# A query product's rest placed right behind the row maximum in VectorE's half of an attention loop, and norm epsilons moved off VectorE

## The chip, the cores and the metric

The kernel runs on one core of one Trainium2 chip. The metric is the device time of one execution in microseconds (us), shorter is better. The engines are TensorE (PE, and PEld for its weight loads), VectorE (DVE), ScalarE (ACT), GpSimd (POOL) and SyncE (SP), which issues most DMAs.

## What is computed

One block of a vision transformer over 32 images of 112x112, each cut into 49 patches of 16x16x3, so 1568 tokens of width 256. Cut to what matters:

```python
h = patches @ W.T + b                          # embedding
a = layernorm(h)
q, k, v = split(a @ w_attn)                    # 16 heads, two q/k halves each, 8 wide
att = softmax(causal(q k^T / 8))               # 32 score maps of 49x49 per image
att = att[:, :, 0] - lambda_full * att[:, :, 1]
out = att @ v
out = out * rsqrt(mean(out * out) + 1e-5) * gamma * (1 - LAMBDA_INIT)
h = h + out @ w_proj
n = layernorm(h)                               # (n - m) / sqrt(v + 1e-5)
h = h + moe(n) + sigmoid(n @ Wsg) * shared_ffn(n)   # 16 experts, top 2
```

Two norms stand inside the attention stage: the RMS norm of each head's output (`1/sqrt(ms/16 + EPS)`, ms a sum of squares) and the second layer norm (`1/sqrt(v + EPS)`).

## The kernel before, in words

Each engine has a program of its own, written out by hand, and semaphores tie them together. The stages are the embedding with the first norm, the attention, the shared feed-forward, and the routed experts in 40 blocks. The change lies in the attention stage, and the first stage is touched only by one GpSimd memset.

**The loop.** `attention` (line 377) runs over 8 chunks `c` of 4 images, each in 8 halves `k` (half the heads of one image). A list `steps` per engine says what the engine does in a half, in that order. An entry `("half", lag, f)` runs `f` for the half `lag` earlier. An entry `("post", {name: after}, post)` runs once in 4 halves, where `(k - after) % 4 == 0`, for a tile of two images. An entry `("qk", lag, f)` runs where `(k - lag) % 8` is 0, 1, 4 or 5, for the product m = 0, 1, 2 or 3 of the chunk two ahead (c + 2). The engine's queue is strictly in that order, so a step that waits holds all that stands behind it. A *period* below is 4 halves, k = 0 to 3 or 4 to 7.

**A half on each engine.** TensorE: `scores` of the half (L1207, a mask product, and 16 small products L1212), `turn` (transposes, L1221) of the half before, post steps, `weigh` (L1234) of two halves before, and then `qk` where due (six matmuls, L1156). VectorE: `row_sums` (L938), `row_max` (L919), `normalise` (two, L944), `centre` (L926, subtracts the row maximum and gives `Sm`, which `turn` reads), `difference` (L952), with post steps between. ScalarE: `part_1` (L674), `part_0` (L668), the exponential (L718), post steps. GpSimd: `part_2` (L588), issues of the `vx` loads (L555), post steps.

**A qk product.** Each of the four products of a chunk (two for queries, two for keys) is cut into three bf16 parts. TensorE makes it into one PSUM bank (bank 3 for chunks 2 to 7). ScalarE rounds it to part 0. VectorE's `qk_rest` (L873) takes product minus part 0 to `rest`. ScalarE rounds `rest` to part 1, GpSimd subtracts to part 2, and 6 DMAs of SyncE per product stack the parts into `Qs` and `Ks` (L446). Since there is one bank, TensorE's next `qk` waits for the `qk_rest` before it:

```python
need(pe, rest1, 4 * c + m - (isinstance(c, int) and c < 2))      # L1180
```

Products m = 0 and 2 are made at the end of TensorE's half k = 0 and 4, products 1 and 3 at the end of the half right after it. SyncE's stack of chunk c (24 DMAs) begins when the last scores of chunk c - 2 are made, as the buffer is theirs, and `scores` of chunk c waits for it.

**The norms.** For the RMS norm GpSimd squares (L595), VectorE sums (`ms`, L958) and applies scale and epsilon (`ms2`, L961), ScalarE does Ln (L724) and Exp with scale -0.5 (L727), and GpSimd makes a Newton step in four small operations (L536 to L542) and scales the output to `ao` (L546). For the layer norm VectorE does the statistics (`st2`, L973; `mv2`, L978) and adds epsilon (`ve2`, L981), ScalarE does Ln and Exp (L735, L738), VectorE makes a Newton step (`q1`, `q2`, `rs2`; L984, L987, L990) and then `hn2x` (L993), which TensorE transposes (L1254).

VectorE's list before is at L1009:

```python
steps = (("post", {"mv2": 12, "ms": 8, "q1": 13}, post), ("half", 3, row_sums), ("half", 0, row_max),
         ("post", {"ve2": 12, "ms2": 8, "q2": 13}, post), ("half", 3, normalise), ("post", {"rs2": 13}, post), ("half", 0, centre),
         ("post", {"hn2": 13}, post), ("half", 3, difference), ("post", {"aT": 10, "h2": 11}, post),
         ("qk", 1, qk_rest), ("half", 0, early_top2), ("post", {"st2": 11}, post))
```

Of the kernel before, what the change touches and what calls it, by code (L numbers as in the profile page):

```python
# [10 lines left out]
ALU = mybir.AluOpType  # L11
ACT = mybir.ActivationFunctionType
# [69 lines left out]
def build(nc, xt, wt, tb, wa, wp, gam, lam, wg, we, wsh, cst, out):  # L82
    ctx = ExitStack()
    with ctx:
# [15 lines left out]
        class Zone:  # L100
# [82 lines left out]
        pad = ea("pad", [128, ROW])  # L183
        three = ea("three", [128, 2 * HP])

        parts = [ea(f"parts{n}", [128, 4, 3, CHUNK], BF16) for n in range(2)]
# [25 lines left out]
        mv2 = ea("mv2", [TT, 2])  # L212
        ve2 = ea("ve2", [TT, 1])
        ln2 = ea("ln2", [TT, 1])
# [77 lines left out]
        rz_done, on_done, att_done = sem("rz_done"), sem("on_done"), sem("att_done")  # L292
        sq_done, ms_done, ms2_done, ln_done, r0_done = (
            sem(n) for n in ("sq_done", "ms_done", "ms2_done", "ln_done", "r0_done"))
        newton = sem("newton")
        ao_done, ao_turned, aT_hi, aT_lo, projected = (
            sem(n) for n in ("ao_done", "ao_turned", "aT_hi", "aT_lo", "projected"))
        h2_done, st2_done, mv2_done, ve2_done, ln2_done, q0_done = (
            sem(n) for n in ("h2_done", "st2_done", "mv2_done", "ve2_done", "ln2_done", "q0_done"))
        newton2, hn2_done, hn2_turned, h2T_done, h2T_hi, h2T_lo = (  # L300
# [209 lines left out]
        def _(pool):  # L510
# [7 lines left out]
            G.memset(pad[:].bitcast(U32)[:, D:ROW], PADROW).then_inc(pool_init, 1)  # L518
            G.memset(three[:], 3.0).then_inc(pool_init, 1)
            G.memset(woff[:], 0).then_inc(pool_init, 1)  # L520
            G.memset(vst[:].rearrange("p t h (j n) -> p (t h j) n", j=2)[:, :, 16:VJ], 1.0).then_inc(pool_init, 1)
# [10 lines left out]
            def norm_tile(tile, b):  # L532

                a = att[b][:].rearrange("p i h d -> p (i h) d")
                pool.wait_ge(r0_done, tile + 1)
                G.tensor_tensor(nt1[:], r0[:], r0[:], ALU.mult).then_inc(newton, 1)  # L536
                pool.wait_ge(newton, 4 * tile + 1)
                G.tensor_tensor(nt2[:], nt1[:], ms2[:], ALU.mult).then_inc(newton, 1)
                pool.wait_ge(newton, 4 * tile + 2)
                G.tensor_tensor(nt3[:], three[:], nt2[:], ALU.subtract).then_inc(newton, 1)  # L540
                pool.wait_ge(newton, 4 * tile + 3)
                G.tensor_tensor(rr[:], r0[:], nt3[:], ALU.mult).then_inc(newton, 1)  # L542

                pool.wait_ge(newton, 4 * tile + 4)
                need(pool, ao_turned, tile)
                G.tensor_tensor(ao[:].rearrange("p i h d -> p (i h) d"), a,  # L546
                                bc(rr[:].unsqueeze(2), [128, 2 * HP, 16]), ALU.mult).then_inc(ao_done, 1)

            pool.wait_ge(pool_init, 9)

# [74 lines left out]
        def _(act):  # L625
# [94 lines left out]
            def post(what, tile, b, c, k):  # L720
                if what == "L":

                    act.wait_ge(ms2_done, tile + 1)
                    A.activation(lnr[:], ms2[:], ACT.Ln).then_inc(ln_done, 1)  # L724
                    act.wait_ge(ln_done, tile + 1)
                    need(act, newton, 4 * tile)
                    A.activation(r0[:], lnr[:], ACT.Exp, scale=-0.5).then_inc(r0_done, 1)  # L727
# [5 lines left out]
                elif what == "l":  # L733
                    act.wait_ge(ve2_done, tile + 1)
                    A.activation(ln2[:], ve2[:], ACT.Ln).then_inc(ln2_done, 1)  # L735
                    act.wait_ge(ln2_done, tile + 1)
                    need(act, newton2, 3 * tile)
                    A.activation(q0[:], ln2[:], ACT.Exp, scale=-0.5).then_inc(q0_done, 1)  # L738
                elif what == "N":
                    act.wait_ge(hn2_turned, tile + 1)  # L740
                    need(act, h2T_lo, tile)
                    need(act, gated, tile)
                    A.activation(h2T[:].rearrange("p k t -> p (k t)"), bank[6 + b][:, 0:KD * TT], ACT.Copy).then_inc(h2T_done, 1)
                    act.wait_ge(h2T_done, tile + 1)
                    A.activation(hn2T_h[:, :, bass.ds(tile * TT, TT)], h2T[:], ACT.Copy).then_inc(h2T_hi, 1)
                elif what == "G":
                    act.wait_ge(gated, tile + 1)
                    A.activation(logits[:, bass.ds(tile, 1), :].rearrange("p a n -> p (a n)"),
                                 bank[7 - b][0:TT, 0:E + 1], ACT.Copy).then_inc(logit_done, 1)
# [59 lines left out]
        def _(dve):  # L809
# [145 lines left out]
            def post(what, tile, b, c, k):  # L955
                if what == "ms":
                    dve.wait_ge(sq_done, tile + 1)
                    V.tensor_reduce(ms[:], sq[:], AX.X, ALU.add).then_inc(ms_done, 1)  # L958
                elif what == "ms2":
                    dve.wait_ge(ms_done, tile + 1)  # L960
                    V.tensor_scalar(ms2[:], ms[:], 1.0 / 16.0, EPS, ALU.mult, ALU.add).then_inc(ms2_done, 1)  # L961
                elif what == "aT":
# [11 lines left out]
                elif what == "mv2":  # L974
# [3 lines left out]
                    V.bn_aggr(mv2[:], st2[:]).then_inc(mv2_done, 1)  # L978
                elif what == "ve2":
                    dve.wait_ge(mv2_done, tile + 1)  # L980
                    V.tensor_scalar(ve2[:], mv2[:, 1:2], EPS, None, ALU.add).then_inc(ve2_done, 1)  # L981
                elif what == "q1":
                    dve.wait_ge(q0_done, tile + 1)
                    V.tensor_scalar(q1[:], q0[:], ve2[:], q0[:], ALU.mult, ALU.mult).then_inc(newton2, 1)  # L984
                elif what == "q2":
                    dve.wait_ge(newton2, 3 * tile + 1)
                    V.tensor_scalar(q2[:], q1[:], -0.5, 1.5, ALU.mult, ALU.add).then_inc(newton2, 1)  # L987
                elif what == "rs2":
                    dve.wait_ge(newton2, 3 * tile + 2)
                    V.tensor_scalar(rs2[:], q0[:], q2[:], None, ALU.mult).then_inc(newton2, 1)  # L990
                elif what == "hn2":
                    dve.wait_ge(newton2, 3 * tile + 3)
                    V.tensor_scalar(hn2x[:, tile, 0:D], h_of(tile), mv2[:, 0:1], rs2[:],  # L993
                                    ALU.subtract, ALU.mult).then_inc(hn2_done, 1)
# [7 lines left out]
            def early_top2(c, k, cc):  # L1002
# [3 lines left out]
                elif isinstance(c, int) and c == NCHUNK - 1 and k >= 4:  # L1006
                    top2(4 + k)

            steps = (("post", {"mv2": 12, "ms": 8, "q1": 13}, post), ("half", 3, row_sums), ("half", 0, row_max),  # L1009
                     ("post", {"ve2": 12, "ms2": 8, "q2": 13}, post), ("half", 3, normalise), ("post", {"rs2": 13}, post), ("half", 0, centre),  # L1010
                     ("post", {"hn2": 13}, post), ("half", 3, difference), ("post", {"aT": 10, "h2": 11}, post),
                     ("qk", 1, qk_rest), ("half", 0, early_top2), ("post", {"st2": 11}, post))

# [417 lines left out]
```

## Time and profile before

| | |
|---|---|
| median of 3 timed runs | 439.25 us (434.3 to 444.04) |
| the profiled execution | 435.75 us, its span 433.9 us |
| busy in the span | PE 345.2 (80%), PEld 306.0 (71%), DVE 308.2 (71%), ACT 192.4 (44%), POOL 204.8 (47%) |
| mean granted clock of TensorE | 0.936 of full speed |
| chain that ended last | PE 53%, DVE 23%, issue 12%, DMA 5%, POOL 3%, ACT 2% |

A busy share is a mean over stages with different limits. Times in the rows further down are us from the start of the span. In a timeline each line is a start, a duration, the engine, the line of the kernel, the operation, what it writes and reads, and in brackets how long the engine had been idle before it and which instruction's end released it. Durations overlap a little at their ends, since instructions are pipelined; the distance from one start to the next is what an instruction costs its engine.

### The profile page before, as it was taken

Reading aid. Unit: us, or ns where it says so; the run is one execution under the profiler, and the core shown is the slowest. Engines: PE = TensorE matmul, PEld = TensorE weight load, DVE = VectorE, ACT = ScalarE, POOL = GpSimd, SP = SyncE. Lnnn points to the kernel's source line nnn. Section 1 sums busy time; section 2 is a strip of 40 time slices with the busy share of each in tenths; the row PEclk is TensorE's granted clock in tenths of the full one; section 3 lists DMA queues with packets and bytes.
Section 4 is the critical chain, followed back from the end, with each engine's and each line's share of the span. In section 5 each row is a group of like instructions: output and inputs, shape, how many; then the busy total and the mean of one; then the engine's idle time right before and its main releaser. Section 6 shows DMA issues by size and latency. Waiting matters only on the chain.

```text
span 433.9 us, 12058 instructions
## 1 busy us (share of the span) xinstructions
PE 345.2 (80%) x4066; PEld 306.0 (71%) x4067; DVE 308.2 (71%) x1051; ACT 192.4 (44%) x559; POOL 204.8 (47%) x316
## 2 busy tenths in 40 slices
PE   3779997998888888999789848978996687798500
PEld 3779996776777777777567738867996587787400
DVE  2789997678888888887999855875775444454257
ACT  4435554445544444444334341534552555566400
POOL 5423463266745455654774320476860544655500
PEclk9889999999999999998999977989998989999855
DMA  7433557565554536372712008722213323434087
GB/s 262 129 86 79 128 101 156 130 204 105 103 108 88 127 79 139 59 154 46 146 51 74 2 0 312 307 75 67 66 58 97 96 80 115 139 111 139 13 221 223
DMA packets 49462, 50.68 MB, mean 117 GB/s; under 512 B 31210, under 2 KB 41198, under 8 KB 49280
## 3 DMA queue, kind: packets, MB, share of 16 engines
q1 hardware_dynamic: 42496, 34.84, 31.5%
q0 software_dynamic: 6912, 15.13, 11.9%
q8 instruction: 32, 0.52, 0.5%
q14 instruction: 22, 0.18, 0.2%
HBM read 23.59 MB, written 15.34 MB: 90 GB/s over the span
## 4 chain that ended last, share of the span: by engine, by line
PE 53%; DVE 23%; issue 12%; DMA 5%; POOL 3%; ACT 2%; SPq 0%; POOLq 0%; DVEq 0%; ACTq 0%
PE bank L1156 22%; PE bank L1167 6%; PE bank L1234 5%; PE bank L1221 5%; PE bank L1329 4%; PE bank L1212 4%; DMA picked<-by,bx 3%; PE bank L1207 3%; DVE smax L919 2%; PE bank L1352 2%; DVE hn2x L993 2%; DVE Sm L926 2%; DVE h L1146 2%; POOL picked L620 2%; DVE h L1144 1%
## 5 line engine op out<-in xcount | busy, mean ns | idle before, releaser
L718 ACT ACTIVATE PT<-bank 98x512 f32<-98x512 f32 x64 | 38.3, 598 | 66.0 <-PE bank L1221 65.9
L620 POOL DMA_INDIRECT picked<-by,bx x40 | 39.3, 984 | 49.0 <-ACT by L803 29.1
L919 DVE TENSOR_REDUCE smax<-bank 128x8 f32<-128x392 f32 x64 | 34.9, 545 | 24.2 <-PE bank L1212 24.1
L614 POOL DMA_INDIRECT slots_x<-hn2x,slot_u x32 | 36.1, 1130 | 23.6 <-DVE slot_u L1075 14.2
L1234 PE MATMUL bank<-vx,PT 98*64 98x64 f32 x1024 | 44.3, 228 | 1.3 <-DVE att L952 1.3
L1221 PE MATMUL bank<-cs,Sm 128*98 128x128 f32 x256 | 41.6, 286 | 2.3 <-DVE Sm L926 2.3
L1234 PEld LDWEIGHTS bank<-vx,PT 98*64 98x64 f32 x1024 | 35.5, 138 | 10.8 <-issue 9.8
L1123 DVE TENSOR_TENSOR bxT_l<-bank,bxT_h 128x256 fp32r<-128x256 f32 x40 | 17.0, 425 | 32.6 <-ACT bxT_h L786 27.0
L515 POOL TENSOR_TENSOR x_l<-xr,x_h 128x588 fp32r<-128x588 f32 x16 | 23.3, 1460 | 35.7 <-ACT x_h L641 34.8
L555 POOL DMA_DIRECT2D vx<-vst x64 | 34.1, 542 | 11.8 <-PE bank L1234 9.9
L1167 PE MATMUL bank<-wt_h,x_h 128*98 128x256 f32 x96 | 29.2, 304 | 9.4 <-DVE wt_l L813 6.7
L926 DVE TENSOR_TENSOR Sm<-bank,smax 128x392 f32<-128x392 f32 x64 | 35.5, 555 | 0.1
L1156 PE MATMUL bank<-hT_h,wa_h 128*128 128x196 f32 x64 | 19.4, 303 | 13.5 <-DVE rest L873 13.5
L1156 PE MATMUL bank<-we_h,bxT_h 128*128 x80 | 27.2, 340 | 2.6 <-issue 2.6
L1221 PEld LDWEIGHTS bank<-cs,Sm 128*98 128x98 f32 x256 | 25.4, 128 | 5.2 <-DVE Sm L926 2.8
L1167 PE MATMUL bank<-wt_l,x_h 128*98 128x256 f32 x96 | 28.7, 299 | 0.0
L1167 PE MATMUL bank<-wt_h,x_l 128*98 128x256 f32 x96 | 28.6, 298 | 0.0
L1352 PE MATMUL bank<-cs,bx 128*128 128x128 f32 x80 | 16.5, 290 | 13.8 <-issue 8.2
L588 POOL TENSOR_TENSOR parts<-rest,parts 128x196 bf16<-128x196 f32 x24 | 13.4, 558 | 27.6 <-ACT parts L674 27.5
L1212 PEld LDWEIGHTS bank<-Ks,Qs 48*49 48x49 bf16 x1024 | 18.3, 100 | 11.5 <-issue 11.5
L1212 PE MATMUL bank<-Ks,Qs 48*49 48x49 bf16 x1024 | 25.1, 185 | 0.0
L1329 PE MATMUL bank<-wsh_h,hs_h 128*98 128x256 f32 x64 | 18.7, 292 | 7.5 <-DVE h L1098 5.3
(193 smaller groups left out, 1166.4 us busy)
## 6 DMA issues: line engine op xcount, KB each, us to landing
we_raw<-we SPq DMA_DIRECT2D x12, 512.0 KB, 7.2
slots_x<-pad POOLq DMA_DIRECT2D x8, 642.5 KB, 6.6
bx<-slots_x SPq DMA_DIRECT2D x40, 128.5 KB
xr<-xt SPq DMA_DIRECT2D x16, 294.0 KB, 3.1
Qs<-parts SPq DMA_DIRECT2D x96, 49.0 KB
Ks<-parts SPq DMA_DIRECT2D x96, 49.0 KB
vx<-vst POOLq DMA_DIRECT2D x64, 52.1 KB, 3.1
yt<-picked SPq DMA_DIRECT2D x16, 196.0 KB
```

What stands on the lines that cost most here:

```text
L555: G.dma_start(vx[n][49 * j:49 * j + 49, j, 0:HP * VW], vst[r:r + 49, bass.ds(tile, 1), :, :].rearrange("p a b c -> p (a b c)")).then_inc(v ...
L614: G.indirect_dma_start(out=slots_x, out_offset=bass.IndirectOffsetOnAxis(ap=slot_u[:, k, i:i + 1], axis=0), in_=hn2x[:, i, :], in_offset=N ...
L620: G.indirect_dma_start(out=picked, out_offset=bass.IndirectOffsetOnAxis(ap=bx[b % BX][:].bitcast(U32)[:, D:ROW], axis=0), in_=by[b % 4][:] ...
L718: A.activation(PT[b][:].rearrange("p a t -> p (a t)"), bank[2][0:TT, :], ACT.Exp).then_inc(exped, 1)
L919: V.tensor_reduce(smax[b][:], s3, AX.X, ALU.max).then_inc(maxed, 1)
L926: V.tensor_tensor(Sm[b][:].rearrange("p m (j s) -> p (m j) s", j=2), s3, bc(smax[b][:].unsqueeze(2), [128, 8, S]), ALU.subtract).then_inc( ...
L1156: last = T.matmul(out, a, b, start=(3 * m + q == 0), stop=(3 * m + q == n - 1))
L1167: last = T.matmul(bank[6 + b][0:TT, 0:D], lhs, rhs, start=(k == 0 and q == 0), stop=(k == KP - 1 and q == 2))
L1212: last = T.matmul(bank[b][SLOT * jj:SLOT * jj + S, m * S:(m + 1) * S], Qs[cc][r, q, n * S:(n + 1) * S], Ks[cc][r, q, n * S:(n + 1) * S], s ...
L1221: last = T.transpose(bank[2][0:TT, m * 128:(m + 1) * 128], Sm[b][:, m, :], ident)
L1234: last = T.matmul(bank[4 + b][r, m * 2 * VN:(m + 1) * 2 * VN].rearrange("p (j n) -> p j n", j=2), PT[b][:, m, r], vx[n][:, :, h0:h0 + VN], ...
L1329: last = T.matmul(bank[4 + tt // 2][0:TT, tt % 2 * D:tt % 2 * D + D], lhs, rhs, start=(b == 0 and q == 0 and tt % 2 == 0), stop=(b == SB - ...
```

## The change

VectorE's list takes the statistics in another order (`ms` ahead of `mv2`), drops the steps `ve2` and `ms2`, and has `qk_rest` right behind `row_max`, where it stood near the end of the half. The epsilon of both norms goes into the bias of ScalarE's Ln (a new tile `eps`, filled by a GpSimd memset), with the scale 1/16 for the RMS norm. GpSimd makes `ms2` for its own Newton step, as a fifth small operation ahead of the four. VectorE's Newton step is regrouped so that epsilon is added in its first operation. Semaphore counts follow.

```diff
+        eps = ea("eps", [128, 1])
...
-        ve2 = ea("ve2", [TT, 1])
...
+            G.memset(eps[:], EPS).then_inc(pool_init, 1)
...
+                pool.wait_ge(ms_done, tile + 1)
+                G.tensor_scalar(ms2[:], ms[:], 1.0 / 16.0, EPS, ALU.mult, ALU.add).then_inc(newton, 1)
                 pool.wait_ge(r0_done, tile + 1)
                 G.tensor_tensor(nt1[:], r0[:], r0[:], ALU.mult).then_inc(newton, 1)
-                pool.wait_ge(newton, 4 * tile + 1)
+                pool.wait_ge(newton, 5 * tile + 2)
                 G.tensor_tensor(nt2[:], nt1[:], ms2[:], ALU.mult).then_inc(newton, 1)
...
-                    act.wait_ge(ms2_done, tile + 1)
-                    A.activation(lnr[:], ms2[:], ACT.Ln).then_inc(ln_done, 1)
+                    if tile == 0:
+                        act.wait_ge(pool_init, 10)
+                    act.wait_ge(ms_done, tile + 1)
+                    A.activation(lnr[:], ms[:], ACT.Ln, bias=eps[:], scale=1.0 / 16.0).then_inc(ln_done, 1)
...
-                    act.wait_ge(ve2_done, tile + 1)
-                    A.activation(ln2[:], ve2[:], ACT.Ln).then_inc(ln2_done, 1)
+                    act.wait_ge(mv2_done, tile + 1)
+                    A.activation(ln2[:], mv2[:, 1:2], ACT.Ln, bias=eps[0:TT, :]).then_inc(ln2_done, 1)
...
-                elif what == "ms2":
-                    dve.wait_ge(ms_done, tile + 1)
-                    V.tensor_scalar(ms2[:], ms[:], 1.0 / 16.0, EPS, ALU.mult, ALU.add).then_inc(ms2_done, 1)
...
-                elif what == "ve2":
-                    dve.wait_ge(mv2_done, tile + 1)
-                    V.tensor_scalar(ve2[:], mv2[:, 1:2], EPS, None, ALU.add).then_inc(ve2_done, 1)
                 elif what == "q1":
-                    V.tensor_scalar(q1[:], q0[:], ve2[:], q0[:], ALU.mult, ALU.mult).then_inc(newton2, 1)
+                    V.tensor_scalar(q1[:], mv2[:, 1:2], EPS, q0[:], ALU.add, ALU.mult).then_inc(newton2, 1)
                 elif what == "q2":
-                    V.tensor_scalar(q2[:], q1[:], -0.5, 1.5, ALU.mult, ALU.add).then_inc(newton2, 1)
+                    V.tensor_scalar(q2[:], q1[:], -0.5, q0[:], ALU.mult, ALU.mult).then_inc(newton2, 1)
                 elif what == "rs2":
-                    V.tensor_scalar(rs2[:], q0[:], q2[:], None, ALU.mult).then_inc(newton2, 1)
+                    V.tensor_scalar(rs2[:], q2[:], 1.5, q0[:], ALU.add, ALU.mult).then_inc(newton2, 1)
...
-            steps = (("post", {"mv2": 12, "ms": 8, "q1": 13}, post), ("half", 3, row_sums), ("half", 0, row_max),
-                     ("post", {"ve2": 12, "ms2": 8, "q2": 13}, post), ("half", 3, normalise), ("post", {"rs2": 13}, post), ("half", 0, centre),
+            steps = (("post", {"ms": 8, "mv2": 12, "q1": 13}, post), ("half", 3, row_sums), ("half", 0, row_max), ("qk", 1, qk_rest),
+                     ("post", {"q2": 13}, post), ("half", 3, normalise), ("post", {"rs2": 13}, post), ("half", 0, centre),
                      ("post", {"hn2": 13}, post), ("half", 3, difference), ("post", {"aT": 10, "h2": 11}, post),
-                     ("qk", 1, qk_rest), ("half", 0, early_top2), ("post", {"st2": 11}, post))
+                     ("half", 0, early_top2), ("post", {"st2": 11}, post))
```

## Rows read from the trace of the kernel before

**Rows 1.** Windows: us, busy of PE PEld DVE ACT POOL, PEclk, DMA share, GB/s.
```profile
111.86:203.30 91.44, 82.05 (x1394) 67.54 (x1393) 74.32 (x297) 42.53 (x128) 49.95 (x109) 0.98 0.50 103
203.30:242.10 38.80, 35.06 (x651) 27.19 (x648) 37.91 (x173) 16.04 (x48) 23.40 (x46) 1.00 0.37 83
```

**Rows 2.** Waits, 70 to 203 us: us in total, times, longest us.
```profile
PE bank L1156 <- DVE rest L873: 13.5, 12, 1.8
```

**Rows 3.** Timeline of PE over one period and its ends.
```profile
134.31 0.34 PE L1207 MATMUL bank<-mask_bf,sel_bf 128*128 128x392 bf16 x1
...
139.88 0.36 PE L1156 MATMUL bank<-hT_h,wa_h 128*128 128x196 f32 x1 [1.18 <-DVE rest L873]
...
140.64 0.34 PE L1207 MATMUL bank<-mask_bf,sel_bf 128*128 128x392 bf16 x1
...
145.56 0.34 PE L1207 MATMUL bank<-mask_bf,sel_bf 128*128 128x392 bf16 x1
```

**Rows 4.** Timeline of DVE in the same period.
```profile
134.17 0.43 DVE L973 BATCH_NORM_STATS2 st<-h 98x6 f32<-98x256 f32 x1
134.70 0.18 DVE L978 BATCH_NORM_AGGREGATE mv<-st 98x2 f32<-98x6 f32 x1
...
135.11 0.20 DVE L938 RECIPROCAL rz<-bank 128x8 f32<-128x8 f32 x1
...
135.65 0.14 DVE L981 TENSOR_SCALAR ve<-mv 98x1 f32<-98x1 f32 x1
...
135.79 0.23 DVE L944 TENSOR_TENSOR bank<-bank,rz 128x64 f32<-128x64 f32 x1
...
137.55 0.57 DVE L919 TENSOR_REDUCE smax<-bank 128x8 f32<-128x392 f32 x1 [0.27 <-PE bank L1212]
...
138.48 0.56 DVE L926 TENSOR_TENSOR Sm<-bank,smax 128x392 f32<-128x392 f32 x1
138.95 0.41 DVE L993 TENSOR_SCALAR hn2x<-h,mv,rs 98x256 f32<-98x256 f32 x1
...
139.47 0.35 DVE L873 SCALAR_TENSOR_TENSOR rest<-bank,parts 128x196 f32<-128x196 f32 x1
...
141.34 0.57 DVE L919 TENSOR_REDUCE smax<-bank 128x8 f32<-128x392 f32 x1 [1.40 <-PE bank L1212]
```

**Rows 5.** Timeline of ACT in the same period.
```profile
136.66 0.20 ACT L738 ACTIVATE q<-ln 98x1 f32<-98x1 f32 x1
...
137.04 0.33 ACT L668 ACTIVATE parts<-bank 128x196 bf16<-128x196 f32 x1
```

**Rows 6.** Timeline of POOL in the same period.
```profile
136.61 0.22 POOL L536 TENSOR_TENSOR nt<-r 128x16 f32<-128x16 f32 x1 [0.87 <-ACT r L727]
...
140.30 0.56 POOL L588 TENSOR_TENSOR parts<-rest,parts 128x196 bf16<-128x196 f32 x1 [1.10 <-ACT parts L674]
```

**Rows 7.** Groups by line, whole span: busy us, mean ns, idle before.
```profile
L735 ACT ACTIVATE ln<-ve 98x1 f32<-98x1 f32 x16 | 3.0, 188 | 2.3 <-DVE ve L981 2.3
L538 POOL TENSOR_TENSOR nt<-nt,ms 128x16 f32<-128x16 f32 x16 | 3.6, 223 | 1.2
```

**Rows 8.** Timeline of DVE and POOL where `hn2x` took longer (chunk 6).
```profile
218.92 0.93 DVE L993 TENSOR_SCALAR hn2x<-h,mv,rs 98x256 f32<-98x256 f32 x1
...
218.43 1.27 POOL L583 TENSOR_TENSOR wsh_l<-wsh_raw,wsh_h 128x512 fp32r<-128x512 f32 x1
```

**Rows 9.** Timeline of DVE behind the last scores.
```profile
250.59 0.17 DVE L961 TENSOR_SCALAR ms<-ms 128x16 f32<-128x16 f32 x1
251.63 0.27 DVE L984 TENSOR_SCALAR q<-q,ve 98x1 f32<-98x1 f32 x1 [0.86 <-ACT q L738]
```

**Rows 10.** Timeline of SP: the stack of chunk 3.
```profile
109.73 7.89 SPq L446 DMA_DIRECT2D Qs<-parts  x12
117.72 8.57 SPq L446 DMA_DIRECT2D Ks<-parts  x12
```

**Rows 11.** Windows of half a us (columns as in rows 1).
```profile
129.50:130.00 0.50, 0.50 (x19) 0.33 (x17) 0.00 (x0) 0.33 (x1) 0.50 (x2) 1.00 0.03 4
```

More of the change, by code:

```diff
@@ L292, in build @@
         rz_done, on_done, att_done = sem("rz_done"), sem("on_done"), sem("att_done")
-        sq_done, ms_done, ms2_done, ln_done, r0_done = (
-            sem(n) for n in ("sq_done", "ms_done", "ms2_done", "ln_done", "r0_done"))
+        sq_done, ms_done, ln_done, r0_done = (
+            sem(n) for n in ("sq_done", "ms_done", "ln_done", "r0_done"))
         newton = sem("newton")
@@ L297, in build @@
             sem(n) for n in ("ao_done", "ao_turned", "aT_hi", "aT_lo", "projected"))
-        h2_done, st2_done, mv2_done, ve2_done, ln2_done, q0_done = (
-            sem(n) for n in ("h2_done", "st2_done", "mv2_done", "ve2_done", "ln2_done", "q0_done"))
+        h2_done, st2_done, mv2_done, ln2_done, q0_done = (
+            sem(n) for n in ("h2_done", "st2_done", "mv2_done", "ln2_done", "q0_done"))
         newton2, hn2_done, hn2_turned, h2T_done, h2T_hi, h2T_lo = (
@@ L534, in norm_tile @@
                 a = att[b][:].rearrange("p i h d -> p (i h) d")
+                pool.wait_ge(ms_done, tile + 1)
+                G.tensor_scalar(ms2[:], ms[:], 1.0 / 16.0, EPS, ALU.mult, ALU.add).then_inc(newton, 1)
                 pool.wait_ge(r0_done, tile + 1)
                 G.tensor_tensor(nt1[:], r0[:], r0[:], ALU.mult).then_inc(newton, 1)
-                pool.wait_ge(newton, 4 * tile + 1)
+                pool.wait_ge(newton, 5 * tile + 2)
                 G.tensor_tensor(nt2[:], nt1[:], ms2[:], ALU.mult).then_inc(newton, 1)
-                pool.wait_ge(newton, 4 * tile + 2)
+                pool.wait_ge(newton, 5 * tile + 3)
                 G.tensor_tensor(nt3[:], three[:], nt2[:], ALU.subtract).then_inc(newton, 1)
-                pool.wait_ge(newton, 4 * tile + 3)
+                pool.wait_ge(newton, 5 * tile + 4)
                 G.tensor_tensor(rr[:], r0[:], nt3[:], ALU.mult).then_inc(newton, 1)
-                pool.wait_ge(newton, 4 * tile + 4)
+                pool.wait_ge(newton, 5 * tile + 5)
                 need(pool, ao_turned, tile)
@@ L547, in norm_tile @@
                                 bc(rr[:].unsqueeze(2), [128, 2 * HP, 16]), ALU.mult).then_inc(ao_done, 1)
-            pool.wait_ge(pool_init, 9)
+            pool.wait_ge(pool_init, 10)
             def load_vx(n, c):
@@ L721, in post @@
                 if what == "L":
-                    act.wait_ge(ms2_done, tile + 1)
-                    A.activation(lnr[:], ms2[:], ACT.Ln).then_inc(ln_done, 1)
+                    if tile == 0:
+                        act.wait_ge(pool_init, 10)
+                    act.wait_ge(ms_done, tile + 1)
+                    A.activation(lnr[:], ms[:], ACT.Ln, bias=eps[:], scale=1.0 / 16.0).then_inc(ln_done, 1)
                     act.wait_ge(ln_done, tile + 1)
-                    need(act, newton, 4 * tile)
+                    need(act, newton, 5 * tile)
                     A.activation(r0[:], lnr[:], ACT.Exp, scale=-0.5).then_inc(r0_done, 1)
```

## The prediction

> **What bounds the kernel now.** I read the windows first, to find the stage and its fullest engine. The attention loop fills 70 to 242 us of the span, and it has two regimes [rows 1]. From 111.86 to 203.30 us TensorE is busy for 82.05 of 91.44 us and VectorE for 74.32, so TensorE leads and neither is full. From 203.30 to 242.10 us, the last two chunks, which have no query products to make, VectorE is busy for 37.91 of 38.80 us. It alone is the bound there.
>
> Then I read the waits, to see what keeps TensorE from being full in the first regime. One wait dominates: `qk` (L1156) waits for VectorE's `qk_rest` (L873), 12 times, 13.5 us together [rows 2]. The timeline of TensorE shows the pattern. From one first score product of a period (134.31) to the next (145.56) are 11.25 us, and TensorE stands still once, for 1.18 us ahead of the `qk` at 139.88 [rows 3]. Twelve such waits are two per chunk in the six chunks that make products. Nowhere else in this period does the view mark TensorE idle.
>
> VectorE's timeline shows why the wait is there [rows 4]. In half k = 1 the row maximum starts at 137.55, and `qk_rest` only at 139.47, behind the centring (138.48), `hn2x` (138.95) and the difference. TensorE had no work left from 139.88 - 1.18 = 138.70 on. VectorE in its turn waits 0.27 and 1.40 us for scores, and the 1.40 is TensorE's stall handed back: the scores of half 2 stand behind the stalled `qk`.
>
> **The move of the rest.** Behind the row maximum the rest starts at about 137.55 + 0.57 less some 0.08 of overlap (neighbouring instructions overlap so: 138.48 + 0.56 = 139.04, the next starts at 138.95), that is at 138.04, and ends at 138.39. That is 0.31 us before TensorE runs out of work at 138.70, so the wait goes whole. Its input is there: ScalarE's part 0 runs from 137.04 to 137.37 [rows 5], 0.67 us ahead. Product 3 has the same place four halves later. I take all 13.5 us of [rows 2]. Bounds: the first wait falls where fewer steps stand between maximum and rest, and may keep up to half a us; on the other side matmuls without a stop overlap at their ends, by under 0.1 us each time, so 13.0 to 14.5.
>
> What is late next? Without the wait TensorE needs 11.25 - 1.18 = 10.07 us for a period. VectorE needs 11.25 - 0.27 - 1.40 = 9.58, less what the other edits take off it (0.34, below): 9.24. So TensorE becomes the bound, and VectorE keeps 0.83 us of slack per period. Three things stand behind the moved instruction. The centring slides by its 0.27, to 138.75, and ends at 139.31. `turn` reads it after the second product (0.76 us, 139.88 to 140.64, now from 138.70) and the next scores (0.34 for their first product alone), so not before 139.80; 0.5 us are left. `hn2x` slides to 139.22 and meets GpSimd's `part_2`, which follows the rest and comes 0.83 behind it now (139.47 to 140.30, [rows 6]), so from 138.87 on. Where `hn2x` met a GpSimd operation, it lasted 0.93 instead of 0.41 and ended 0.15 after it, 219.85 against 218.43 + 1.27 [rows 8]. With an operation of 0.56 that makes 0.2 to 0.6 us more; I take 0.3, inside the 0.83, so it costs nothing. The row maximum of half 2 may be that much late, which `turn` notices only a half later.
>
> SyncE's stacks come closer together. The one for chunk 3 starts at 109.73, when chunk 1's last scores are made, is issued by 126.29 [rows 10], and its transfers have died down by 129.50 [rows 11]. That is 19.8 us. The chunk starts at 134.31, 24.6 after the release, and two waits less make 22.2. So 2.4 us remain.
>
> **The epsilons.** VectorE loses `ve2` and `ms2`, 135.65 to 135.79: 0.14 us per period. `ms` ahead of `mv2` fills the time in which `mv2` waited for the statistics: they end at 134.60, `mv2` starts at 134.70 instead of overlapping by 0.1, so 0.2 more. Together 0.34 per tile. In the first regime this is slack. In the second VectorE is the bound, and its four periods give 4 x 0.34 = 1.4 us. Behind the last scores the tiles run one after the other and the norm lies on the path. There q1 had waited 0.86 us for ScalarE, whose Ln waited for `ms2`, ended at 250.76 [rows 9]. Reading `ms` it starts some 0.4 earlier (0.17 and the hand-over, and the 0.2 of the order), and the last tile saves its epsilon add with hand-over, 0.2. That is 0.6 us.
>
> What they add: `ms2` on GpSimd, for which the nearest row is a small operation of the same size, 0.223 [rows 7]; I bound it by 0 and the 0.56 of `part_2`. GpSimd waits 0.87 us for ScalarE's r0 right there [rows 6], and the sum `ms` is ready before that, so it is hidden at either end. Without that cover it would delay `ao` by its length, which TensorE asks for two halves later. A bias taken from a tile is shown by no row. ScalarE's Ln costs 0.188 without one [rows 7]; I bound the addition by 0 and by as much again, and take 0, the nearest row. Two Ln stand ahead of q0, so q0, ended at 136.86 [rows 5], comes at worst 0.38 later. Behind it wait q1, the row sums and the maximum, which had 0.27 of idle time ahead of it; the 0.1 left over stays within the 0.31 of the rest. In the tail the worst end costs 0.6 and takes that gain away. The regrouped Newton step has three instructions as before, of 0.14 to 0.27 each; 0 within 0.1 either way. The fill of `eps` is one small GpSimd operation (0 to 0.22) ahead of the first image; 0.
>
> The Trainium skill states in "ScalarE: Activation LUTs", section "What ACT_TABLE_LOAD costs", that each pointer operand of one value per partition adds about 93 ns to an ACTIVATE. As an estimate by that page q0 comes 0.19 later, within the 0.27, and the tail gives 0.3 instead of 0.6, so that the sum would be 15.2 instead of 15.5. No row here shows it.
>
> **Sum.** 13.5 + 1.4 + 0.6 = 15.5 us. The stages behind wait for the attention's end and move up with it. The profiled execution took 435.75 (span 433.9 and 1.85 around it): it becomes 420.2. The timed runs spread by 10 us around a median of 439.25, from which it is 423.7. With the profiled one the two inner of four executions lie around 437.5; I forecast 437.5 - 15.5 = 422.0. Not counted is TensorE's clock, granted at 0.98 of 2.4 GHz in the first regime [rows 1].
>
> **Rivals.** *VectorE becomes the bound.* If `hn2x` and GpSimd lock each other out for long, VectorE's 9.24 pass 10.07. For: [rows 8] show the collision, and after the change it is met in every period with a product and an `hn2x`, nine of twelve. Against: `part_2` lasts 0.56, and VectorE has 0.83 spare. If it cost three times what [rows 8] show, 3 x 0.52 = 1.56, a period would take 10.8, and 9 x 0.73 = 6.6 us would be given back: 428.6. The Trainium skill, "SBUF — State Buffer", section "SBUF: two separate sides", says that VectorE and GpSimd share one port pair as an exclusive lock, which the loser waits for through the whole instruction. By that rule the stall can't outlast the one GpSimd operation, and [rows 8] agree with 0.15 us behind its end.
>
> *The stack lands late.* Its 19.8 us pass 22.2 if the closer traffic slows it by over 2.4. At 3.7 slower, five chunk starts lose 1.3 each, 6.5 us: 428.5. Against: the transfers die down well before the release of the next.
>
> *The wait only changes place.* The centring is late for `turn` by all that the product was early; 0.5 us is not much. If the 1.18 come back whole at `turn`, only 1.4 + 0.6 remain: 435.5, no change that shows. For: [rows 4] leave VectorE full from the maximum to the difference. Against: TensorE runs a product and scores in between.
>
> *Slower.* The rest now stands ahead of the centring, so whatever holds the rest holds the centring, `turn`, and the exponential behind it, which the old order did not. The holder would be part 0 on ScalarE. Today it ends 0.67 us early. If it came later than 138.04 by more than the spare 0.5 plus the 1.18 won, that is 1.7 us, so past 139.7, each period would be longer than before; at 2.2 late in 12 periods 6 us are lost, of which 2.0 come back from the epsilons: 441.5. ScalarE would have to be 2.4 to 2.9 us later than in [rows 5], which bias operands alone cannot do.
>
> **How the numbers follow.** Forecast 0.78; VectorE the bound 0.06; stack late 0.04; wait changes place 0.08; slower 0.04. The time is that of the forecast, 422.0. The range goes from 415 (434.3, the lowest run, less 15.5, and 3.5 more if the collisions of the second regime and the one fall of the clock go too) to 431 (the first two rivals with 2.5 of the spread). About 2 % is what a measurement of this kernel can tell from no change, here under 430.5 against 439.25. Faster holds the forecast and the first two rivals less a little, 0.87; same the third and that remainder, 0.10; slower 0.03, as part of the fourth stays within 2 %.
>
> **What would show it.** In the profile of the changed kernel the wait of `qk` for the rest should be gone or under 2 us, the period about 10.1 us, and TensorE without a marked wait in it. VectorE should still wait for scores, less than 1 us per period. `hn2x` should last 0.5 to 1.0 in periods with products. The second regime should be 1.4 us shorter. The prediction is wrong if `turn` waits for the centring, if scores wait for a stack, if VectorE no longer waits for scores in the first regime, or if ScalarE's part 0 releases the rest.

## The result, and the profile after

The changed kernel takes 421.85 us in the median of 10 runs (419.49 to 429.73), the kernel before 439.14 us in 10 runs (434.3 to 444.04). The ratio is 0.9623, with a 95 % interval of 0.9576 to 0.9671. The forecast was 422.0. The profiled execution took 421.65 us with a span of 419.4, that is 14.1 us and 14.5 us less than before; 15.5 were forecast. The time of 422.0 is met to 0.15 us, and that is luck: the base of 437.5 lay 1.6 below the median of the ten runs, and the medians differ by 17.3 us, 1.8 more than forecast, so that the two errors cancel. The terms of the sum are partly wrong too, as will be seen. Some executions of each kernel show a lower granted clock and take longer, and the ratios here and below compare only the others, so they need not be the quotients of the medians.

The page of the changed kernel: busy time with shares of the span, and the shares of the chain that ended last.

```profile
PE 343.1 (82%) x4066; PEld 304.1 (73%) x4067; DVE 305.3 (73%) x1019; ACT 191.5 (46%) x559; POOL 207.6 (49%) x333
...
PE 55%; DVE 17%; issue 12%; DMA 7%; ACT 3%; POOL 2%; another core or an unknown queue 2%; SPq 2%; POOLq 0%; ACTq 0%; DVEq 0%
```

VectorE's share of the chain went from 23 to 17 %, while its busy time hardly changed. That is what it looks like when an engine does the same work and is waited for less.

Windows of the changed kernel, columns as in [rows 1]: the steady part of the regime with products, and the two last chunks.

```profile
111.00:188.20 77.20, 77.20 (x1348) 64.29 (x1349) 70.99 (x272) 39.97 (x122) 49.33 (x112) 1.00 0.56 118
188.20:227.00 38.80, 35.80 (x656) 27.57 (x652) 37.88 (x167) 16.61 (x48) 24.12 (x50) 1.00 0.36 82
```

TensorE is now busy in all of 77.20 us, where it was busy in 82.05 of 91.44 [rows 1]. In the second window VectorE is still the full engine, 37.88 of 38.80.

The waits of the changed kernel from 60 to 205 us (us in total, times, longest).

```profile
DVE smax L923 <- PE bank L1210: 7.3, 12, 1.3
...
DVE q L982 <- ACT q L742: 4.9, 10, 0.6
...
PE bank L1252 <- DVE hn2x L991: 1.3, 1, 1.3
...
PE bank L1219 <- DVE Sm L930: 1.0, 3, 0.3
...
PE bank L1154 <- DVE rest L877: 0.4, 1, 0.4
```

The 13.5 us in 12 waits of [rows 2] have become 0.4 us in one. `turn` waits for the centring 3 times, 1.0 us together, all in chunk 6 (192.76 to 203.71 us), where the kernel before has such waits too. Of VectorE's 12 waits for scores the 9 before 95 us make up 6.9 of the 7.3 us. The wait for `hn2x` is that for the one of 2.04 us shown further down. New is a wait of VectorE for ScalarE's `q0`, 10 times and about half a us each.

One period on TensorE, and then on VectorE (start, duration, engine, line, operation, idle time before it).

```profile
128.13 0.34 PE L1205 MATMUL bank<-mask_bf,sel_bf 128*128 128x392 bf16 x1
...
132.45 0.36 PE L1154 MATMUL bank<-hT_h,wa_h 128*128 128x196 f32 x1
...
133.21 0.34 PE L1205 MATMUL bank<-mask_bf,sel_bf 128*128 128x392 bf16 x1
...
133.80 0.64 PE L1219 MATMUL bank<-cs,Sm 128*98 128x128 f32 x4
...
138.15 0.34 PE L1205 MATMUL bank<-mask_bf,sel_bf 128*128 128x392 bf16 x1
```

```profile
130.90 0.21 DVE L982 TENSOR_SCALAR q<-mv,q 98x1 f32<-98x1 f32 x1 [0.57 <-ACT q L742]
...
131.38 0.57 DVE L923 TENSOR_REDUCE smax<-bank 128x8 f32<-128x392 f32 x1 [0.15 <-PE bank L1210]
131.86 0.35 DVE L877 SCALAR_TENSOR_TENSOR rest<-bank,parts 128x196 f32<-128x196 f32 x1
...
132.63 0.55 DVE L930 TENSOR_TENSOR Sm<-bank,smax 128x392 f32<-128x392 f32 x1
133.11 0.77 DVE L991 TENSOR_SCALAR hn2x<-h,mv,rs 98x256 f32<-98x256 f32 x1
```

The period is 138.15 - 128.13 = 10.02 us instead of 11.25 [rows 3]; 10.07 was forecast. The second product (132.45) has no idle mark. The rest ends at 132.21, 0.24 us ahead of it (0.31 forecast). The centring ends at 133.18, and `turn` comes at 133.80, so 0.62 are left (0.5 forecast).

Where the 14.5 us of the span are, stretch by stretch (each worked out from the starts of the first score products, of the first shared-expert product on VectorE, and the span):

| stretch | before | after | won | forecast |
|---|---|---|---|---|
| up to the first scores | 70.01 | 70.27 | -0.26 | 0 |
| chunks 0 to 5, with products | 133.29 | 117.93 | 15.36 | 13.5 |
| next three periods of chunks 6 and 7 | 29.95 | 29.38 | 0.57 | 1.0 |
| last period and tail | 26.14 | 26.21 | -0.07 | 0.9 |
| behind the attention | 174.5 | 175.6 | -1.1 | 0 |

Three of the rows need a remark. In the second, the last period of chunk 5 took 12.73 us before, 1.48 more than the 11.25 of the periods ahead of it. The window from 197.5 to 201.0 us in it had a mean granted clock of 0.51, so TensorE was at the lower of its two levels, 1.2 instead of 2.4 GHz, behind 1.5 us with 1.36 busy at 1.00. The changed kernel has 1.00 in the whole of its window above. So 13.9 us of the 15.36 are waits (13.1 that the views mark, and 0.8 that they do not: a period shrank by 1.24 where 1.18 were marked), and 1.5 are a fall of the clock that one profiled execution had and the other had not. Whether such a fall is chance or comes with the waits is not shown. The three kernels of this document in which the whole wait stands (before, experiment 2, and the second kernel of experiment 5) had one, two and three of them in chunks 0 to 5 of their profiles, the ten others none, so a part of the 17.3 us between the medians may be clock.

The row of the last period and tail holds a fall of the clock in the changed kernel, which is taken up under the tail below. The row behind the attention shows nothing: that stage is the same in all kernels here, and it took 171.9 to 181.1 us in the profiles of the experiments.

The second regime on VectorE, and GpSimd beside its first two `hn2x`.

```profile
188.07 0.43 DVE L974 BATCH_NORM_STATS2 st<-h 98x6 f32<-98x256 f32 x1
...
192.62 2.04 DVE L991 TENSOR_SCALAR hn2x<-h,mv,rs 98x256 f32<-98x256 f32 x1
...
203.57 0.80 DVE L991 TENSOR_SCALAR hn2x<-h,mv,rs 98x256 f32<-98x256 f32 x1
...
212.93 0.68 DVE L991 TENSOR_SCALAR hn2x<-h,mv,rs 98x256 f32<-98x256 f32 x1
...
217.45 0.43 DVE L974 BATCH_NORM_STATS2 st<-h 98x6 f32<-98x256 f32 x1
```

```profile
192.35 0.86 POOL L576 DMA_DIRECT2D slots_x<-pad  x1
193.10 1.39 POOL L586 TENSOR_TENSOR wsh_l<-wsh_raw,wsh_h 128x512 fp32r<-128x512 f32 x1
...
202.95 1.26 POOL L586 TENSOR_TENSOR wsh_l<-wsh_raw,wsh_h 128x512 fp32r<-128x512 f32 x1
```

From one statistics instruction of the view to the last are 29.38 us, of which the three `hn2x` take 2.04 + 0.80 + 0.68 = 3.52. Before, the same stretch was 203.17 to 233.11, 29.94 us, with 1.95 + 0.93 + 0.40 = 3.28. Without `hn2x` these are 25.86 and 26.66: the epsilon edits took 0.80 us off VectorE here, and `hn2x` gave 0.24 back.

Groups by line over the whole span: busy us, mean ns, idle before.

```profile
L728 ACT ACTIVATE lnr<-ms,eps 128x16 f32<-128x16 f32 x16 | 4.8, 300 | 2.2 <-DVE ms L962 2.1
...
L739 ACT ACTIVATE ln<-mv,eps 98x1 f32<-98x1 f32 x16 | 4.5, 279 | 2.7 <-DVE mv L979 2.7
...
L537 POOL TENSOR_SCALAR ms<-ms 128x16 f32<-128x16 f32 x16 | 3.1, 196 | 6.3 <-DVE ms L962 5.2
```

Ln with a bias from a tile lasts 279 ns where it lasted 188 without [rows 7], 91 more. GpSimd's `ms2` costs 196 ns.

### The profile page after: what moved, and what is told of

Its sections match the earlier page's. It is cut to its first block, busy times and chain, and to the rows that moved or that the text cites. A ratio compares the mean times of both kernels' runs of the same rounds, so it can differ in the third digit from the quotient of the medians.

```text
span 419.4 us, 12046 instructions
## 1 busy us (share of the span) xinstructions
PE 343.1 (82%) x4066; PEld 304.1 (73%) x4067; DVE 305.3 (73%) x1019; ACT 191.5 (46%) x559; POOL 207.6 (49%) x333
## 4 chain that ended last, share of the span: by engine, by line
PE 55%; DVE 17%; issue 12%; DMA 7%; ACT 3%; POOL 2%; another core or an unknown queue 2%; SPq 2%; POOLq 0%; ACTq 0%; DVEq 0%
PE bank L1154 20%; PE bank L1232 7%; PE bank L1219 7%; PE bank L1165 6%; PE bank L1210 4%; PE bank L1327 3%; DMA picked<-by,bx 3%; PE bank L1205 3%; DVE h L1144 2%; DMA xr<-xt 2%; PE bank L1350 1%; DMA bx<-slots_x 1%; DVE h L1142 1%; POOL picked L623 1%
## 5 line engine op out<-in xcount | busy, mean ns | idle before, releaser
L1165 PEld LDWEIGHTS bank<-wt_h,x_h 128*98 128x98 f32 x96 | 17.1, 179 | 9.9 <-POOL x_l L515 9.9
L1154 PE MATMUL bank<-hn2T_l,wsh_h 128*128 128x392 f32 x64 | 22.5, 351 | 1.0 <-issue 1.0
```

What stands on the lines that cost most here:

```text
L1154: last = T.matmul(out, a, b, start=(3 * m + q == 0), stop=(3 * m + q == n - 1))
L1165: last = T.matmul(bank[6 + b][0:TT, 0:D], lhs, rhs, start=(k == 0 and q == 0), stop=(k == KP - 1 and q == 2))
```

## The experiments

My theory: the gain is the move of the rest alone, the epsilon edits matter only where VectorE is full, and TensorE is the bound of the first regime afterwards. Rivals: the epsilon edits made the room that the move needs; VectorE is the new bound; the time lies in the order of rest and centring. All kernels here do the whole computation; they differ in the order of steps and in where epsilon is added. Each was run beside the kernel before, whose median was 442.56 us beside experiments 1 to 4, 442.45 beside 5 and 6, and 445.93 beside 7. The intervals of the ratios are 1.4 to 4 % wide, so what is shown below is shown mainly by the periods and waits of the profiles.

**1. The move alone, on the kernel before.** The epsilons stay as they were.

```diff
-("half", 3, row_sums), ("half", 0, row_max),
+("half", 3, row_sums), ("half", 0, row_max), ("qk", 1, qk_rest),
...
-                     ("qk", 1, qk_rest), ("half", 0, early_top2), ("post", {"st2": 11}, post))
+                     ("half", 0, early_top2), ("post", {"st2": 11}, post))
```

> The kernel before with qk_rest moved behind the row maximum and nothing else; both epsilons stay where they were. Theory: the move is worth 13.5 to 14 us and the epsilons half a us to 2, so this run takes 423 to 425 us (0.965 of before), with a period of 10.0 to 10.1 us in the first regime. Rival, the epsilons made the room: VectorE with ve2 and ms2 (0.34 us more per period) is the bound, the period is 10.3 us or more, and the time 427 or more.

Measured: 423.47 us (418.39 to 423.78), ratio 0.955 (0.9432 to 0.9667). The steady periods are 10.00 to 10.02 us. One period is 10.8: there the scores of chunk 2 wait for a stack.

```profile
109.32 0.34 PE L1207 MATMUL bank<-mask_bf,sel_bf 128*128 128x392 bf16 x1 [0.72 <-DMA Ks<-parts]
```

So the move needs no room made by the epsilons. The rival with the late stack exists, but cost 0.7 us in one chunk (0.2 in the last kernel of experiment 7) instead of 6.5 in five.

**2. The epsilon edits alone.** The rest goes back to its old place in the changed kernel.

```diff
-("half", 0, row_max), ("qk", 1, qk_rest),
+("half", 0, row_max),
...
-                     ("half", 0, early_top2), ("post", {"st2": 11}, post))
+                     ("qk", 1, qk_rest), ("half", 0, early_top2), ("post", {"st2": 11}, post))
```

> The changed kernel with qk_rest back near the end of the half; only the epsilons are changed. Theory: TensorE still waits for the rest, 12 times and 12.5 to 13.5 us, the period stays near 11.2 us, and the time is 0.5 to 2 us below before (0.996 to 0.999). Rival, the epsilons shorten the way to the rest: the wait falls to 10 us or less and the time by 4 or more.

Measured: 442.12 us (434.68 to 450.27), ratio 0.9958 (0.9883 to 1.0032), period 11.32. The wait is all there (view of the waits):

```profile
PE bank L1154 <- DVE rest L877: 13.9, 12, 1.7
```

The edits are worth no change that this measurement shows. In the profile their three periods of chunks 6 and 7 take 29.38 us as in the changed kernel, so the 0.57 us won there are theirs and not the move's.

**3. The rest behind the centring.** One step later than in the change.

```diff
-("half", 0, row_max), ("qk", 1, qk_rest),
+("half", 0, row_max),
...
-("half", 0, centre),
+("half", 0, centre), ("qk", 1, qk_rest),
```

> The changed kernel with qk_rest behind the centring, so about 0.97 us later in the half (from 131.86 to 132.83 in the changed kernel's trace), 0.8 us too late for TensorE. Theory, the time goes with how late the rest ends: waits of 0.7 to 0.85 us come back in nearly each of 12 periods, 8 to 10 us, so 430 to 432 us, 0.98 of before. Rival, the gain is due to the centring or the exponential being ordered otherwise: the time stays within 2 us of the changed kernel.

Measured: 429.83 us (428.19 to 431.95), ratio 0.9725 (0.9621 to 0.9829), period 10.80.

```profile
PE bank L1154 <- DVE rest L877: 8.4, 12, 1.0
```

The rest starts 1.46 us behind the start of the row maximum where it started 0.48 behind it. Of these 0.98 us the changed kernel had 0.24 to spare, which leaves 0.74; the wait marked in a steady period is 0.72, and the period is 0.78 longer. The place of the rest in the list sets the time, and no other edit is needed to explain it.

**4. The rest ahead of the row maximum.** One step earlier.

```diff
-("half", 0, row_max), ("qk", 1, qk_rest),
+("qk", 1, qk_rest), ("half", 0, row_max),
```

> The changed kernel with qk_rest one place further ahead, in front of the row maximum. Theory, TensorE is the bound of the first regime and the rest is no longer on the path: within 1 us of the changed kernel, the period 10.0 us, the row maximum about 0.15 us later. Rival, the rest is still what ends last: 2 us or more faster. Second rival, VectorE is held by part 0 there: 2 us or more slower.

Measured: 421.66 us (417.28 to 423.3), ratio 0.9514 (0.9404 to 0.9624). The first period falls from 9.63 to 9.01, since the one wait that was left goes too (0.4 us on TensorE's matmul, 0.6 on its weight load). The steady periods stay at 10.01. The rest now waits for ScalarE:

```profile
DVE rest L877 <- ACT parts L671: 3.7, 6, 0.8
```

So TensorE is the bound of the steady periods: an earlier rest gains nothing there, and VectorE's waits of up to 0.8 us cost nothing.

**5. The order of ScalarE's part 0, in both kernels.** Part 0 goes behind the exponential. This tries the rival on the slower side: in the new order whatever holds the rest holds the centring as well.

```diff
-steps = (("qk", 2, part_1), ("qk", 1, part_0), ("half", 1, exp_half),
+steps = (("qk", 2, part_1), ("half", 1, exp_half), ("qk", 1, part_0),
```

In the changed kernel:

> The changed kernel with ScalarE's part 0 behind the exponential of its half instead of ahead of it, so that it ends some 1.0 us after the row maximum. Theory (the forecast's slower rival): VectorE stands at the rest with the centring behind it, twice in each of 12 periods with 0.9 to 1.0 us each; the wait of the next product comes back at 0.7 to 0.8 us and VectorE's period passes TensorE's, so the period is 11 to 12 us and the time 432 to 442. Rival, the new place is safe whatever ScalarE does: within 2 us of the changed kernel.

Measured: 439.29 us (434.81 to 444.97), ratio 1.0025 (0.9925 to 1.0125), period 11.35.

```profile
DVE rest L877 <- ACT parts L671: 20.6, 24, 0.9
...
PE bank L1154 <- DVE rest L877: 8.9, 12, 1.3
...
PE bank L1219 <- DVE Sm L930: 5.5, 11, 0.8
```

The whole gain is gone. The chain stands in these three rows: part 0 holds the rest, the rest holds the product and the centring, and the centring holds `turn`.

In the kernel before:

> The kernel before, with ScalarE's part 0 behind the exponential in the same way. Theory: in the old place the rest comes 1.4 us after the row maximum's end, part 0 is there by then, and the time is that of the kernel before within 2 us. Rival: a later part 0 costs the old order as much as the new one, 8 us or more.

Measured: 445.91 us (438.49 to 451.18), ratio 1.0124 (0.9925 to 1.0322). TensorE's wait for the rest is 14.1 us in 12 times, the rest waits for part 0 only 0.5 us, and periods without a clock fall are 11.25. The median is 3.5 us above that of the kernel before, where 2 were expected, but the interval of the ratio holds 1. The old place was late enough to hide a late part 0; the new place lives on part 0 being early.

**6. The collisions of the second regime.** GpSimd's splits of the shared weights go one half later, away from `hn2x`.

```diff
-SPLIT_AT = ((1, 5), (1, 7), (6, 1), (6, 3), (6, 5), (6, 7))
+SPLIT_AT = ((1, 5), (1, 7), (6, 2), (6, 3), (6, 6), (6, 7))
```

> The changed kernel with two of GpSimd's splits of the shared weights (L586) moved from halves 1 and 5 of chunk 6 to halves 2 and 6, so that they no longer stand beside hn2x. Theory, hn2x and GpSimd lock each other out and that ate the epsilons' gain in the second regime: hn2x in chunk 6 falls from 2.04 and 0.80 us to 0.4 to 0.7, VectorE is the bound there, and the time falls by 1.2 to 2 us. Rival, the long hn2x is hidden or the collision moves to another instruction: within 0.5 us.

Measured: 417.29 us (415.39 to 428.2), ratio 0.9595 (0.9509 to 0.968). VectorE and GpSimd in the same stretch as above:

```profile
187.97 0.43 DVE L974 BATCH_NORM_STATS2 st<-h 98x6 f32<-98x256 f32 x1
...
192.52 0.71 DVE L991 TENSOR_SCALAR hn2x<-h,mv,rs 98x256 f32<-98x256 f32 x1
...
202.13 0.41 DVE L991 TENSOR_SCALAR hn2x<-h,mv,rs 98x256 f32<-98x256 f32 x1
...
211.12 0.40 DVE L991 TENSOR_SCALAR hn2x<-h,mv,rs 98x256 f32<-98x256 f32 x1
...
215.45 0.43 DVE L974 BATCH_NORM_STATS2 st<-h 98x6 f32<-98x256 f32 x1
```

```profile
192.26 0.86 POOL L576 DMA_DIRECT2D slots_x<-pad  x1
192.99 1.18 POOL L558 DMA_DIRECT2D vx<-vst  x2
```

The stretch takes 27.48 us instead of 29.38, and `hn2x` 1.52 instead of 3.52. Both differences are about 2 us: `hn2x` beside the splits explains the stretch. In the times it does not show: the ratio is 0.9595, that of the changed kernel 0.9623.

**7. Repeats and combinations.** Side by side on one chip: the changed kernel again; with the splits moved; with the splits moved and the rest ahead of the row maximum; and with the splits and the rest moved as in 1 and 6, but the old epsilons.

> The changed kernel as it is, on the same chip as the three that follow. Both theories: 0.955 to 0.965 of before, 421 to 424 us, hn2x of about 2.0 and 0.8 us in chunk 6.

> The version with the two splits beside other halves once more. Theory, the two collisions of hn2x in chunk 6 cost 1.7 us on the path: 1.5 to 3 us below the changed kernel. Rival, the first run of it was a lucky draw: within 0.7 us of the changed kernel.

> That version with the rest also ahead of the row maximum. Theory, the first period of chunk 0 gains the 0.6 us seen in its own run, the rest of the loop nothing: 0 to 1 us below the version with the splits moved, the fastest of all. Rival, VectorE's longer hn2x there (0.93 against 0.78) and its waits for part 0 cost as much as that gains: no difference.

> The kernel before with the rest moved and the two splits moved, and the epsilons where they were. Theory, the epsilons are worth their 0.34 us per period where VectorE is the bound, and the collisions had hidden it: 1 to 2 us slower than the version with the splits moved and the epsilons changed, its periods in chunks 6 and 7 longer by 0.2 to 0.35 us. Rival, they are worth nothing even there: within 0.5 us, the periods the same.

| kernel | median us (lowest to highest) | ratio (95 %) |
|---|---|---|
| changed, again | 426.0 (424.29 to 431.29) | 0.9618 (0.955 to 0.9686) |
| splits moved | 420.68 (419.18 to 445.35) | 0.9502 (0.9423 to 0.9582) |
| splits moved, rest first | 423.21 (418.32 to 435.77) | 0.9579 (0.9502 to 0.9657) |
| splits moved, old epsilons | 425.56 (421.1 to 440.69) | 0.9593 (0.9488 to 0.9699) |

The medians do not lie as was expected: the first is 2 us above its 421 to 424, the second 5.3 below the first instead of 1.5 to 3, the third above the second instead of below it, and the last 4.9 above the second instead of 1 to 2. But the intervals overlap, so no order among these four is shown by the times. The traces tell more. With the old epsilons and few collisions VectorE needs, from the same statistics to the same:

```profile
187.29 0.43 DVE L973 BATCH_NORM_STATS2 st<-h 98x6 f32<-98x256 f32 x1
...
191.83 0.61 DVE L993 TENSOR_SCALAR hn2x<-h,mv,rs 98x256 f32<-98x256 f32 x1
...
201.68 0.42 DVE L993 TENSOR_SCALAR hn2x<-h,mv,rs 98x256 f32<-98x256 f32 x1
...
211.06 0.41 DVE L993 TENSOR_SCALAR hn2x<-h,mv,rs 98x256 f32<-98x256 f32 x1
...
215.41 0.43 DVE L973 BATCH_NORM_STATS2 st<-h 98x6 f32<-98x256 f32 x1
```

That is 28.12 us, less 1.44 of `hn2x` 26.68: the 26.66 of the kernel before. With the new epsilons (experiment 6) it is 27.48 - 1.52 = 25.96. So the edits are worth 0.72 us over three tiles here and 0.80 in the first comparison, and they do so with and without collisions. They take nothing off the first of the three tiles, where `q1` waits for `q0`, and 0.35 to 0.46 us off each of the other two. The third kernel of the table repeats what experiment 6 showed: 27.47 us with 1.52 of `hn2x`.

The moved splits also bring the next wait to light. In the kernel with the old epsilons TensorE's first scores of chunk 7 wait for their stack (timeline of TensorE); no wait of VectorE is marked behind it:

```profile
206.83 0.34 PE L1207 MATMUL bank<-mask_bf,sel_bf 128*128 128x392 bf16 x1 [0.55 <-DMA Ks<-parts]
```

The repeat with splits moved, which has the new epsilons, has the same wait at 0.75 us. There `q1` waits 0.57 us behind it and the third `hn2x` takes 0.72 us, so its stretch is 28.49 us instead of the 27.48 of experiment 6, which is the same kernel and does not have the wait. Why the stack is late in one execution and not in the other is not shown.

## Why the prediction was right, and where it was not

**The wait goes whole: right.** 13.5 us were forecast and 13.9 came from waits in the profiles, inside the 13.0 to 14.5. Experiments 1 and 2 show that the move is the cause, and experiments 3 and 4 that its place is just early enough: a step later keeps 8.4 us of the wait, a step earlier gains 0.6 us once, in the first period, where the prediction had left up to half a us.

**TensorE is late next: right.** The period is 10.02 us against 10.07, and TensorE is busy in all of the window. VectorE keeps 0.57 + 0.15 = 0.72 us of idle time in the period, against 0.83. One sign came out otherwise than it was put: in the steady periods VectorE hardly waits for scores any more, 0.15 us in every second one. Its slack stands ahead of `q1` instead, in the wait for `q0`. That wait has two sources. VectorE is early, and `q0` is late: it ends at 130.86, 2.73 us into the period, where it ended 2.55 into it [rows 3, 5]. The 0.18 between them is what two biases at 0.09 cost.

**The bias at nothing: wrong.** I took the lower end, 0, and the trace shows 0.09 us each. This is the first term that was mis-sized. The Trainium skill, "ScalarE: Activation LUTs", section "What ACT_TABLE_LOAD costs", puts a pointer operand at about 93 ns, and the groups by line agree: 279 against 188 ns, 300 against 210. In the steady periods it is hidden, as forecast.

**The second regime, 1.4 us: too much.** In its first three periods 1.0 was forecast and 0.57 came; in the stretch of the fourth it was 0.3 of 0.34 (under the tail). The epsilon edits gave 0.80: three times the 0.34, less 0.20 in which `q1` waited for `q0` in the first of them, which comes from the biases. `hn2x` took 0.24 back. The prediction priced `hn2x` against GpSimd for the first regime alone and let the second regime's collisions stand as they were. But they depend on which instruction of GpSimd runs when `hn2x` comes, and the change moved both: 1.95, 0.93, 0.40 us became 2.04, 0.80, 0.68.

**The tail, 0.6 us: too much, and hidden in the profile.** Of the last tile but one the way from the statistics to `hn2x` fell from 2.83 to 2.55 us, of the last from 2.15 to 2.06. That is 0.37 instead of 0.6, since each Ln is longer by its bias. Then the first of these two `hn2x` came beside GpSimd and lasted 0.84 us instead of 0.41 (timeline of VectorE):

```profile
235.36 0.21 DVE L982 TENSOR_SCALAR q<-mv,q 98x1 f32<-98x1 f32 x1 [0.96 <-ACT q L742]
...
236.11 0.84 DVE L991 TENSOR_SCALAR hn2x<-h,mv,rs 98x256 f32<-98x256 f32 x1
```

Not all of that counts: before, TensorE's transposes of `ao` started 3.78 us behind the statistics, just behind the end of GpSimd's `ao` and not of `hn2x`, and they start 3.67 behind them now. That the row in the table shows no gain at all has another cause, the clock. Here is the projection of the last tile but one on TensorE, from its first matmul to the first one behind it, in the profile of the changed kernel and then in its repeat of experiment 7:

```profile
238.43 0.53 PE L1154 MATMUL bank<-wp_h,aT_h 128*98 128x256 f32 x1 [0.82 <-DVE aT_l L965]
...
239.83 0.73 PE L1259 MATMUL bank<-wg_sb,h2T 128*98 128x17 f32 x4
```

```profile
242.03 0.36 PE L1154 MATMUL bank<-wp_h,aT_h 128*98 128x256 f32 x1 [0.82 <-DVE aT_l L965]
...
242.81 0.44 PE L1259 MATMUL bank<-wg_sb,h2T 128*98 128x17 f32 x4
```

The granted clock is 0.50 from 238.50 to 240.00 us, the lower level, and 1.00 in the repeat from 242.00 to 243.00. From the one line to the other are 1.40 us, in the repeat 0.78 (0.80 in the kernel before). In the repeat and in experiment 6 the last period and tail take 25.57 and 25.58 us, 0.57 and 0.56 less than before, where 0.9 was forecast. Some 0.3 of that come ahead of the statistics of the last tile but one, and 0.25 to 0.28 behind them. So the tail gave less than half of its 0.6.

**What covered the misses.** Without the clock the two small terms gave about 1.1 us of the 2.0. The profiled execution before had a fall of the clock in the loop (1.5 us), the one after had one in the tail (0.6), and the stages behind gave 1.1 back. Beside a gain of 14.5 these are small, and the medians can't tell them apart.

**The rivals.** VectorE as the bound: the collision is met as forecast, but `hn2x` lasts 0.48 and 0.78 us by turns in the steady periods where it lasted 0.41, so it costs 0.07 or 0.37 us and not the 1.56 of this rival, and VectorE still has 0.72 us of idle time beside it. Once, in chunk 6, it costs that much: 2.04 us. The stack: real once in experiment 1, hidden in the changed kernel. The wait that only changes place: `turn` has 0.62 us to spare. The slower rival: its mechanism is as it was put, and experiment 5 shows it. Its break-even was put at one hold of 1.7 us per period. Shown is the same sum in two: 24 holds of 20.6 / 24 = 0.86 us, two per period, bring the period to 11.35, where the kernel before stood. I had overlooked that both products of a period pay.

## What to carry to other kernels

In a queue of strict order, first ask which step is waited for by the fullest engine, and place it right where its own input is ready: here one instruction of 0.35 us, 1.4 us earlier, was worth 14 us in 12 periods. Look then at what now stands behind it, because its supplier has become a supplier of all of that. Small savings on an engine count only where it is full, and there they can be taken back by whichever instruction of another engine the new timing lets it meet, so let no single profile price such a meeting. And before a gain that is missing from a profile is put down to a wait, read the granted clock of that stretch: here 0.6 us in the tail were clock.

## What the hardware showed that was not expected

An `hn2x` can be held by more than one GpSimd instruction in a row. Alone it takes 0.40 us. In experiment 6 it starts at 192.52, inside a DMA issue of GpSimd (192.26 to 193.12), and ends at 193.23, 0.11 behind it. In the changed kernel the same issue (192.35 to 193.21) is followed by a split (193.10 to 194.49), and the `hn2x` that began at 192.62, before the split did, ends at 194.66, 0.17 behind the split. So it waited through the rest of the issue and then through an instruction that came after it. The kernel before has the same meeting (`hn2x` at 207.71, 1.95 us), which the rows of the prediction leave out. One instruction that begins later is enough: in the tail of the changed kernel `hn2x` began at 236.11, GpSimd's `ao` lasted from 236.18 to 236.80, and `hn2x` ended at 236.95.

The prediction took from the Trainium skill, "SBUF — State Buffer", section "SBUF: two separate sides", that the loser waits through the other's whole instruction, and concluded that the stall can't outlast the one GpSimd operation. The measurement decides otherwise here: 2.04 us for two in a row. That GpSimd's spans are rough leaves some doubt on the exact ends, not on the 2.04 us, which VectorE's own row shows.
